# Filler products in front of seven TensorE waits in the middle of an eight-core graph network

**Profiler page.** The page is one execution under the profiler, slowest core; times in us unless marked ns, Lnnn a source line. Parts: engine busy times, 40 slices in busy tenths (PEclk is TensorE's granted clock), DMA queues, the critical chain, the costliest instruction groups (busy, mean ns, idle before and its releaser), DMA issues. The chain is left out here.

```text
span 761.8 us, 14593 instructions; the slowest of 8 cores (759.5 to 761.8 us)
## 1 busy us (share of the span) xinstructions
PE 627.0 (82%) x3745; PEld 468.7 (62%) x3745; DVE 609.5 (80%) x3681; ACT 490.2 (64%) x1553; POOL 245.6 (32%) x905
## 2 busy tenths in 40 slices
PE   5899999999999999999488798686491677679886
PEld 4677777777777778888244443332370565557886
DVE  5988899999999999999899799978636545347775
ACT  1135788888888888887458579677351135465663
POOL 3656665555555555555400000000210630000000
PEclk9999999999999999999779889779596778899997
DMA  2790000000000000000000000000300001110001
GB/s 60 171 276 1 2 2 2 2 2 1 2 2 2 3 2 2 2 2 1 2 0 1 1 1 1 0 1 1 111 3 5 2 0 29 28 56 0 1 1 56
DMA packets 11458, 15.90 MB, mean 21 GB/s; under 512 B 2349, under 2 KB 6254, under 8 KB 11118
## 3 DMA queue, kind: packets, MB, share of 16 engines
q1 hardware_dynamic: 11374, 14.95, 7.2%
HBM read 12.79 MB, written 2.16 MB: 20 GB/s over the span
## 5 line engine op out<-in xcount | busy, mean ns | idle before, releaser
L142 PE MATMUL eig_pQ<-IAQ 128*128 128x256 bf16 x731 | 124.4, 272 | 0.5 <-PEq L160 0.5
L719 PE MATMUL eig_pD<-big,L_W 128*128 128x256 f32 (+1 forms) x306 | 90.9, 379 | 0.0
L647 ACT ACTIVATE eig_mu<-eig_pS,tiny 128x1 f32<-128x1 f32 x126 | 32.9, 261 | 80.5 <-PE eig_pS L778 77.8
L142 PEld LDWEIGHTS eig_pQ<-IAQ 128*128 128x128 bf16 x731 | 74.9, 105 | 14.6 <-issue 0.7
L981 DVE SCALAR_TENSOR_TENSOR eig_prod<-eig_shifts,eig_d,eig_R 128x64 f32<-128x64 f32 x256 | 60.9, 277 | 0.3
L988 DVE SCALAR_TENSOR_TENSOR eig_R<-eig_R,eig_ne,eig_prod 128x64 f32<-128x64 f32 x256 | 60.5, 277 | 0.0
L778 PEld LDWEIGHTS eig_pS<-eig_X 128*128 128x128 f32 x252 | 37.4, 187 | 36.2 <-POOL eig_X L549 34.7
L795 PE MATMUL eig_pP<-IAQ,eig_X 128*128 128x256 f32 (+62 forms) x252 | 56.9, 307 | 1.3
L548 POOL TENSOR_SCALAR eig_wxm<-eig_wxl,eig_rb,eig_floor 128x1 f32<-128x1 f32 x126 | 47.1, 374 | 28.1 <-DVE eig_rb L393 25.3
L780 PE MATMUL eig_pC<-eig_X,eig_A 128*128 128x1 f32 x252 | 47.9, 259 | 8.0 <-DVE eig_A L350 5.2
L581 ACT ACTIVATE eig_hb<-x,eig_b_b,eig_b_r 128x128 f32<-128x128 f32 x128 | 52.4, 483 | 0.5 <-POOL eig_b_b L456 0.5
(11 more groups left out here) (565 smaller groups left out, 1938.4 us busy)
## 6 DMA issues: line engine op xcount, KB each, us to landing
x<-in_Wih SPq DMA_DIRECT2D x1, 1024.0 KB, 6.6
x<-in_Whh SPq DMA_DIRECT2D x1, 1024.0 KB, 8.6
rest<-x SPq DMA_DIRECT2D x16, 64.0 KB, 2.4
x<-rest SPq DMA_DIRECT2D x1, 1024.0 KB, 5.4
out<-x SPq DMA_DIRECT2D x4, 256.0 KB, 3.2
L_W<-in_L_W SPq DMA_DIRECT2D x2, 128.0 KB
srow_i<-in_srow_i SPq DMA_DIRECT2D x1, 128.0 KB
x<-in_x SPq DMA_DIRECT2D x8, 0.5 KB, 10.4
```

What stands on the lines that cost most here:

```text
L142: nc.tensor.matmul(bank[:, 0:FILL], bits[:, 0:P], bits[:, 0:FILL], start=True, stop=True)
L719: last = nc.tensor.matmul(pD[j][:, first * P:(first + count) * P], T["L0_W1"][:, j * P:(j + 1) * P], big[:, bass.ds(of_pair(k, l) + first ...
```

**Timings so far.**

| what | value |
|---|---|
| time, median of 3 runs | 763.84 us |
| the profiled execution's own time | 763.48 us |
| its span on the slowest core (all cores 759.5 to 761.8) | 761.8 us |
| TensorE busy / VectorE busy / ScalarE busy | 627.0 / 609.5 / 490.2 us |
| first product of `lstms` (L1902) starts at | 673.71 us |
| TensorE's wait for `y` of the second pair (L1467, until 547.92 us) | 4.65 us |
| its wait for the softmax weights (L1622, until 592.33 us) | 6.18 us |
| its wait for `h1` of the second pair (L1778, until 634.57 us) | 4.69 us |
| its wait for `h2` of the second pair (L1778, until 659.43 us) | 5.89 us |

**Reference program.**

```python
# second layer: attention over 256 edges, 4 heads
Xq = (H @ W_lin.T).reshape(bt, n, h, dh);  Xv = (H @ W_val.T).reshape(bt, n, h, dh)
e = einsum('behd,hd->beh', leaky_relu(Xq[:, src] + Xq[:, dst], 0.2), a) + log(A0[src, dst] + 1e-8)
attn = segment_softmax(e, src)
Y = segment_sum(attn[..., None] * Xv[:, dst], src) @ W_out.T
# third layer: U are the eigenvectors of the normalised Laplacian
agg = U.T @ features;  out = U @ (relu(agg @ W1 + b1) @ W2 + b2)
# fourth layer, its head; four small LSTMs over windows of the nodes follow
h = relu(adj @ (x @ Wg0 + bg0));  h = relu(adj @ (h @ Wg1 + bg1))
```

**Modification.** Seven runs of filler products are put ahead of waits of TensorE. `FILL` is 256 columns, so the factor is the number of products. Where a bank could still be read, a wait for its reader goes ahead of the fillers. `softmax` gets one more argument, the bank that its fillers write.

```diff
 # scores, TensorE, step "yT" (once for each of the two pairs)
+                        if l == 0:
+                            keep_clock(nc, second[0][:, 0, :], ident, 24 * FILL)
                         if l == 0 and k:
                             p.wait_ge(S["var"], k)
 # softmax, TensorE
+            keep_clock(nc, idle, ident, 56 * FILL)
             p.wait_ge(z_ready, 1)
             nc.tensor.transpose(banks[0], z[:, :], ident).then_inc(zt_ready, 1)
 ...
             nc.tensor.matmul(banks[2], ZT[:, :], Qt, start=True, stop=True).then_inc(u_done, 1)
+            keep_clock(nc, idle, ident, 48 * FILL)
             p.wait_ge(weighted, 1)
 # layers, TensorE
                 if name == "g":
+                    if k:
+                        p.wait_ge(S["wk"], mark(k - 1, 0))
+                    keep_clock(nc, middle[0][:, 0, :], T["IAQ"][:, 0:P], (48, 28)[k] * FILL)
                     flip(k, "h1", "g", middle, 0, h1, T["U"][:, :])
 ...
                 if name == "a":
+                    if k:
+                        p.wait_ge(S["ck"], mark(k - 1, 0))
+                        keep_clock(nc, outer[0][:, 0, :], T["IAQ"][:, 0:P], 36 * FILL)
                     flip(k, "h2", "a", outer, 0, h2, T["adjT"][:, :])
```

More of the change, by code:

```diff
@@ L1560, in signed_vectors, with softmax @@
     return nc.vector.tensor_scalar(z[:, :], z[:, :], ns[:, :], None, ALU.mult)
-def softmax(nc, T, bank, banks, sb, sem, scratch, M):
+def softmax(nc, T, bank, banks, idle, sb, sem, scratch, M):
     s, m, r = (M[n][:, :] for n in "smr")
@@ L2172, in build @@
                 scores(nc, T, N[0], B, lane, d_, sem, raw, D, weights_loaded, scratch, M, Q)
-            softmax(nc, T, B[0][:, 0, :], [B[l][:, 0, 0:P] for l in range(1, LANES)], s_, sem, scratch, M)
+            softmax(nc, T, B[0][:, 0, :], [B[l][:, 0, 0:P] for l in range(1, LANES)], B[0][:, 1, :], s_, sem, scratch, M)
             with ExitStack() as deeper:
```

**After the run.** Change in run time: +0.65%.

The changed kernel takes 768.32 us (median of 10 runs) against 763.69 us before: 1.0065 of it, 95% interval 1.0055 to 1.0076, so 4.6 us slower. The forecast was 762.0 us. Executions in which one die ran at a lower clock and took longer (here 779.9 and 783.1 us) are left out of every ratio and span, and of the times of the experiments, which are medians of the executions that remain (for this kernel 768.3 us).

The account below looks back on a forecast made before the run. No engine is full: the path runs in turn through TensorE, VectorE and ScalarE, with low-clock restarts after long waits. Gains 7 + 2 + 0.4 less 7.8 us give about 1.6 to 2 us of 763.84: 762.0 us, range 758.0 to 766.0.

Parts of the forecast that it names:

- The cost: Opening fillers in the scores and softmax delay the serial path: together 7.8 us lost, less 0.4 us on the small transposes.
- the gain: Fillers remove low-clock restarts: about 7 us at the gather, both `g` and `a`, another 2 us behind the scores' first transposes.
- the two delays: At the block openings, fillers outlast the wait: first transposes of the scores some 4.3 us late, softmax chain 3.5 us late.
- each restart in the layers: A restart saves 1.83 us on sixteen products, part hidden; 2.0 us each at first gather and first `g`, 1.2 second `g`, 1.8 `a`.
- the strongest way to the other side: Clock rises later, or falls again in the 2 us behind later fillers; half the gains lost, delays stay: about 766 us.
- the 2 us behind the first transposes of the scores: In the scores, behind their first transposes, the raised clock was to gain another 2 us.

**Why the prediction was wrong.**

The forecast was a gain of under 2 us, to 762.0 us; measured was a loss of 4.6 us, to 768.3 us. It was a sum of a cost and a gain. The cost was nearly right, and the gain failed.

**The main cause of the loss is the two runs of fillers with which TensorE opens a block.** They cannot start before the block opens, they start at the low clock, and they end after the data they stand in front of. The 24 ahead of the first transposes of the scores moved these from 6.45 to 10.43 us behind the solver's last product; the 56 of softmax hold the transpose of the signed vectors until 8.0 us after the block's opening in the mean of the eight cores (8.3 on core 7), instead of 5.1. With these two runs cut to 3 and 22 products the kernel took 760.5 us: 7.7 us less, and 0.9946 of the kernel before (0.9922 to 0.9969). With only these two runs in it, and none of the other five, it took 768.2 us, 4.6 us more than before.

**The step that said so held.** The prediction priced the two delays at 4.3 and 3.5 us, from the length of a filler at the low clock; the timelines of the changed kernel show 4.0 and 3.0 us in the mean of the cores, 4.4 and 3.2 on core 7. The main cause of the loss was thus foreseen, but as the smaller side of a sum.

**The step that failed is the gain: 9 us were put down; the mean core kept about 4.7, the slowest about 3** (7.0 and 7.6 us of overrun, less the 2.2 us by which the mean core became slower and the 4.6 us by which the time did). It failed in two ways.

- *The clock was taken as held once the fillers had raised it.* The prediction credited each restart in the layers with its full saving, and named the loss of half of the gains, at 766 us, as the strongest way to the other side. On the mean core that is what happened. Behind the fillers 1.4 to 3.2 us of idle time are left, and on some cores the granted clock stays at 1.00 through that rest and falls just after the work has begun again: on core 7 to 0.67 in the 3.4 us of the first `g`, whose second half then takes 2.07 instead of 1.16 us. From the second `a` to the LSTMs, three cores took 12.5 us and five still 14.1 to 14.2, as before. The first gather, behind the softmax weights, lost half of its gain on all eight cores: 9.0 us before, 8.0 with the 48 fillers, 7.15 with 60. With four of the five later runs lengthened and the openings left as they were, the kernel went from 768.3 to 765.4 us, so 2.9 us of the changed kernel's time hang on the rests. Where the lengthened fillers left only 0.1 us of rest (ahead of the softmax weights, the second `g` and the second `a`), all eight cores kept the gain.
- *One core was forecast, and the time is the slowest of eight.* Before, every core fell to the low clock at every long wait, and their spans lay within 2.3 us. Afterwards each core keeps or loses each gain by itself: over nine executions the mean core takes 762.9 us, the slowest 767.1. So about half of the loss is on the mean core (760.7 us before) and the rest is spread. The rests are only a part of that spread. In the profiled execution cores 0, 1, 6 and 7 fell behind the other four by 1.2 us up to the transpose in softmax, where their opening fillers ran longer at the low clock; by 1.6 us in the stage to the first `g`, where VectorE was slower; and by 1.5 us in the stages from there to the LSTMs.

The sizes of the gains in the layers were not the fault. With the openings cut to 3 and 22 products and the four later runs lengthened, the kernel took 758.6 us and the clock was held in the layers, on one core not at the first `g`: the first gather with what follows gains 1.9 us, the first `g` 1.7 on seven cores, the second `g` 1.3, `a` 1.5: 6.4 us, forecast as 2.0, 2.0, 1.2 and 1.8. Too large was the 2 us behind the first transposes of the scores: from these to the opening of softmax the mean of the cores needs 36.8 us in the changed kernel against 37.8 before, a gain of 1.0 (0.7 on core 7).

The Trainium skill, in "TensorE: Matmul & The Clock Gate" under "HAM oscillation — how this bites in real kernels", describes waits between bursts of matmuls that bring the clock to half, so that each next burst starts cold. The traces agree: behind the three long waits in the layers of the kernel before, sixteen products that take 1.95 us at the full clock took 3.75 to 3.79. The same page, under "What's actually happening", says that the gate judges activity on a schedule of its own that does not start with the kernel, so that the moment of the change varies from run to run. That fits the eight cores of the changed kernel: all but core 7 leave the solver within 1.4 us of each other, and after the same rest of 1.96 or 1.97 us ahead of the second `a` three keep the clock and five lose it; which moment the gate looked at is in none of these traces.

Of the outlier in the profiled execution (core 7 left the unchanged solver at 537.57 us, the others at 533.9 to 535.3) no run here shows the reason; the timed runs do not depend on it, as their slowest core was 766 to 769 us in every one.

**What to carry to other kernels.**

Fillers that keep the clock up are free only up to the moment when their wait ends, so size them by the time between the moment at which the engine can start them and that end, at the clock that holds there: after a block opens that was 0.7 and 5.1 us here, not the 5.8 and 8.8 us of idle time that the profile shows in front of the product. A wait that is covered only in part may still lose the clock; cover it to the end, and see in the timelines of all cores whether the products behind it are short. On several cores a gain that comes on some and not on others is worth what the slowest core gets.

**What the runs showed of the hardware that was not expected.**

A rest of the same length has both outcomes. Ahead of the second `a` of the changed kernel it is 1.96 or 1.97 us on every core. Core 0 kept the clock, as two others did:

```profile
663.53 1.16 PE L1782 MATMUL g_B<-adjT,x 128*128 128x128 f32 x8 [1.96 <-ACT x L1363]
665.07 1.16 PE L1782 MATMUL g_B<-adjT,x 128*128 128x128 f32 x8 [0.38 <-ACT x L1363]
```

Core 4 lost it in the second lane, as four others did at this place:

```profile
657.77 1.16 PE L1782 MATMUL g_B<-adjT,x 128*128 128x128 f32 x8 [1.96 <-ACT x L1363]
659.31 2.05 PE L1782 MATMUL g_B<-adjT,x 128*128 128x128 f32 x8 [0.38 <-ACT x L1363]
```

At the first `g`, with 1.40 us left behind the fillers, core 4 kept the full clock through it and the gather behind it; with 1.48 us core 2 lost it. With about 1.4 us there, seven of eight cores kept it in the kernel with the openings cut and four later runs lengthened, and one of eight in the kernel with the same four lengthened and the openings as they were.

The wait for the first `g` itself is 8.4 to 8.6 us on four cores of the changed kernel and 6.8 to 7.0 on the other four, and behind it stands VectorE, whose small operations are stretched while GpSimd casts the LSTM weights. On core 7 the way from L213 to L1689 takes 6.9 us, on core 5 it takes 5.4. Two small operations of the norm, and what GpSimd did beside them, on core 7:

```profile
614.15 1.28 POOL L1728 TENSOR_TENSOR Wih_lo<-x,Wih_hi 128x512 fp32r<-128x512 f32 x1
614.25 1.20 DVE L213 TENSOR_TENSOR g_ln_sa<-g_ln_sta 128x8 f32<-128x8 f32 x1
...
617.33 0.60 POOL L1726 CAST Whh_hi<-x 128x512 fp32r<-128x512 f32 x1
617.43 0.52 DVE L218 TENSOR_SCALAR g_ln_qa<-g_ln_qa 128x8 f32<-128x8 f32 x1
```

and on core 5:

```profile
609.62 0.28 DVE L213 TENSOR_TENSOR g_ln_sa<-g_ln_sta 128x8 f32<-128x8 f32 x1
...
611.83 0.17 DVE L218 TENSOR_SCALAR g_ln_qa<-g_ln_qa 128x8 f32<-128x8 f32 x1
```

Both stretched operations on core 7 end 0.02 us after the GpSimd instruction that began before them. GpSimd runs these casts and subtractions on both cores, so what differs is which of VectorE's operations meet them. In the kernel before, L213 and L218 take 0.17 us each in the norm of the second pair, where GpSimd is idle. Over the cores of these kernels the stage from the first `o` to the first `g` took 11.5 to 13.3 us. An earlier gain can be given back here: with the openings cut and the four later runs lengthened the stage ahead of the first `o` was 1.9 us shorter than before, and then all cores took 13.1 us to the first `g`, 0.3 more than the mean before. The Trainium skill, "GPSIMD Engine Reference" under "1. Specifications", says that GpSimd shares its SBUF interfaces with VectorE, with contention for some VectorE instructions, those with two SBUF inputs among them; the stretched L213 has two. L218, with one tile as its input, was stretched as well (0.52 against 0.17 us). No run here took the casts away, so that this is the whole of it is not shown.
